# A decoder layer on one core: normalisations on ScalarE, router and expert products re-staggered at the end of the attention loop

**Profiler page.** One profiled execution on the slowest core, in us unless ns is written; L12 is line 12 of the kernel. 1 busy time (PEld: TensorE's weight loads), 2 busy tenths in 40 slices (PEclk: granted clock), 3 DMA queues, 4 the chain that ended last, 5 costly groups with the idle time before them and its releaser, 6 DMA issues.

```text
span 333.0 us, 7206 instructions
## 1 busy us (share of the span) xinstructions
PE 284.0 (85%) x2516; PEld 196.3 (59%) x2516; DVE 214.4 (64%) x874; ACT 175.7 (53%) x510; POOL 187.4 (56%) x207
## 2 busy tenths in 40 slices
PE   3985966999998589699999998898579957999997
PEld 1873444754556346467777877786354417964487
DVE  5599999999995753666755779894443650424411
ACT  3287454585553037998888886367412531133310
POOL 3058997979750223697887877884100587008800
PEclk9997899999999899999999999699789995999999
DMA  7820000000001727757476764521006700059001
GB/s 222 263 66 0 1 1 1 3 0 1 0 3 32 189 76 212 224 161 246 143 227 198 217 186 153 145 54 37 0 0 167 181 2 0 1 124 259 1 2 32
DMA packets 28262, 31.88 MB, mean 96 GB/s; under 512 B 5633, under 2 KB 20417, under 8 KB 28225
## 3 DMA queue, kind: packets, MB, share of 16 engines
q1 hardware_dynamic: 27936, 31.34, 32.1%
q10 hardware_dynamic: 288, 0.07, 0.1%
HBM read 20.94 MB, written 10.45 MB: 94 GB/s over the span
## 4 chain that ended last, share of the span: by engine, by line
PE 59%; DVE 26%; ACT 6%; POOL 5%; issue 3%; DMA 1%; POOLq 0%; DVEq 0%; ACTq 0%
PE ps L1560 9%; PE ps L1611 8%; PE ps L1594 6%; PE ps L1596 6%; DVE ps L1059 5%; PE ps L1535 5%; PE ps L1515 5%; PE ps L1380 4%; DVE ps L1062 4%; PE ps L1495 4%; PE ps L1548 4%; DVE ps L1051 4%; DVE region L1068 4%; POOL region L662 3%; ACT region L855 2%
## 5 line engine op out<-in xcount | busy, mean ns | idle before, releaser
L855 ACT ACTIVATE region<-region,nmax 128x120 f32<-128x120 f32 x128 | 49.0, 387 | 14.2 <-DVE nmax L1159 14.2
L627 POOL TENSOR_TENSOR region<-region,maskadd 128x480 f32<-128x480 f32 x32 | 41.8, 1329 | 17.5 <-DMA region<-rel_rows 17.3
L1560 PE MATMUL ps<-hvo,region 120*128 120x128 f32 x256 | 36.7, 294 | 10.5 <-DVE region L1182 10.5
L1560 PEld LDWEIGHTS ps<-hvo,region 120*128 120x128 f32 x256 | 33.3, 203 | 14.0 <-DVE region L1182 11.9
L1283 DVE TENSOR_TENSOR region<-hk,ps 128x512 f32<-128x512 f32 x28 | 19.2, 684 | 31.9 <-ACT hk L867 31.9
L662 POOL TENSOR_TENSOR region<-region,hvo 128x512 f32<-128x512 f32 x22 | 27.2, 1271 | 21.3 <-DMA hvo<-pw_rows 20.4
L867 ACT ACTIVATE hk<-ps 128x512 f32<-128x512 f32 x28 | 16.7, 596 | 38.1 <-PE ps L1596 38.1
L1611 PE MATMUL ps<-hk,region 128*128 128x128 f32 x224 | 27.9, 288 | 6.8 <-POOL region L662 6.5
L1059 DVE TENSOR_REDUCE ps<-ps 128x8 f32<-128x96 f32 x128 | 33.1, 259 | 0.0
L642 POOL TENSOR_TENSOR region<-region,rden 128x480 f32<-128x480 f32 x32 | 31.6, 987 | 2.5
L1611 PEld LDWEIGHTS ps<-hk,region 128*128 128x128 f32 x224 | 27.4, 204 | 8.2 <-POOL region L662 7.4
(11 more groups left out here) (170 smaller groups left out, 558.3 us busy)
## 6 DMA issues: line engine op xcount, KB each, us to landing
rel_rows<-region SPq DMA_DIRECT2D x32, 302.0 KB, 3.1
region<-rel_rows SPq DMA_DIRECT2D x64, 120.0 KB, 2.6
hvo<-pw_rows SPq DMA_DIRECT2D x8, 256.0 KB, 5.0
region<-in_W SPq DMA_DIRECT2D x2, 512.0 KB, 4.4
hvo<-pw_rows SPq DMA_DIRECT2D x4, 224.0 KB, 4.5
hvo<-pw_rows SPq DMA_DIRECT2D x4, 192.0 KB, 4.2
hvo<-pw_rows SPq DMA_DIRECT2D x4, 160.0 KB, 4.2
xs<-in_x SPq DMA_DIRECT2D x2, 256.0 KB, 3.6
```

What stands on the lines that cost most here:

```text
L627: nc.gpsimd.tensor_tensor(rel[:, m % 3, half, :, :].rearrange("p k (j b) -> p k j b", b=2), rel[:, m % 3, half, :, :].rearrange("p k (j b) ...
L855: ins = nc.scalar.activation(pbuf[:, k % 4, b, :], pbuf[:, k % 4, b, :], ACT.Exp, bias=nmax[:, c:c + 1], accum_out=rsum[:, c:c + 1])
L1560: ins = nc.tensor.matmul(ps[:, Y_BANK, bl * C:(bl + 1) * C], pT[:, k % 4, bl, :], hvo[:, g * GB + bl, q, place * C:(place + 1) * C], start ...
```

**Timings so far.**

- time, median of 3: 336.94 us (336.0 to 337.01)
- the profiled execution: 334.78 us, its span 333.0 us
- TensorE (PE) busy: 284.0 us, 85%
- VectorE (DVE) busy: 214.4 us, 64%
- GpSimd (POOL) busy: 187.4 us, 56%
- ScalarE (ACT) busy: 175.7 us, 53%
- the chain that ended last: PE 59%, DVE 26%, ACT 6%, POOL 5% of the span

**Reference program.**

```python
def _L0_xattn_ref(q, k, v, ...):
    ...
    out = out.reshape(Bq, Lq, D_V * N_HEADS) @ Wo + residual
    mean = out.mean(-1, keepdims=True)
    var = out.var(-1, keepdims=True)
    return (out - mean) / jnp.sqrt(var + 1e-05) * ln_g + ln_b

def _L0_ffn_ref(x, Wg, W1, W2, W3, Ws1, Ws2, Ws3):
    ...
    router = xf @ Wg
    top_logits, idx = jax.lax.top_k(router, K)
    probs = jax.nn.softmax(top_logits.astype(jnp.float32), axis=-1)
    w = jnp.zeros((n, E), x.dtype).at[jnp.arange(n)[:, None], idx].add(probs)
    h = silu(einsum('tc,ech->eth', xf, W1)) * einsum('tc,ech->eth', xf, W2)
    y = einsum('eth,ehc,te->tc', h, W3, w)
    hs = silu(xf @ Ws1) * (xf @ Ws2)
    return y + hs @ Ws3

x = x + _L0_xattn_ref(_layernorm(x), ctx_1024, ...)
x = x + _L0_ffn_ref(_layernorm(x), ...)
```

**Change tried.** The first group's two normalisations are computed on ScalarE (as the second group's already were), with the shift (minus mean times inverse root) on VectorE one step after the variance; VectorE waits for their result ahead of the multiplication. The turn of the normalised tokens goes from step 18 to the end of step 17, the router's product from step 19 to 18, and the router's small operations from steps 19 and 20 to steps 18, 19 and 20. The loop holds three units instead of five, one in each of the last three steps, and the VectorE product of each comes a step after its TensorE products. The second group's turn and router leave the first down projection: the turn stands behind unit 12, the router behind unit 13.

```diff
-        POST_AT = {HALF + 1: (0, 1, 2), HALF + 2: (3, 4, 6), HALF + 3: (7, 8, 9), HALF + 4: (10,)}
-        Z3_AT = HALF + 5
-        ROUTE_STAGES_AT = {Z3_AT + 1: (0, 1, 2, 3, 4, 5, 6), Z3_AT + 2: (7, 8, 9, 10, 11, 12)}
+        POST_AT = {HALF + 1: (0, 1, 2), HALF + 2: (4, 6), HALF + 3: (7, 8, 9)}
+        NORM_AT_STEP = {HALF + 2: 0, HALF + 4: 1}
+        Z3_AT = HALF + 4
+        ROUTE_STAGES_AT = {Z3_AT + 1: (0, 1), Z3_AT + 2: (2, 3, 4, 5, 6), Z3_AT + 3: (7, 8, 9, 10, 11, 12)}
         GATES_AT = 3
-        EARLY_UPS = {STEPS - 3: (0,), STEPS - 2: (1, 2), STEPS - 1: (3, 4)}
-        UP_EARLY = 5
-        POST_BESIDE = {5: (0, 1), 6: (2,), 7: (3,), 10: (7, 8), 11: (9,), 12: (10,)}
-        NORM_BESIDE = (8, 13)
+        EARLY_UPS = {STEPS - 3: (0,), STEPS - 2: (1,), STEPS - 1: (2,)}
+        UP_EARLY = 3
+        POST_BESIDE = {3: (0, 1), 4: (2,), 5: (3,), 8: (7, 8), 9: (9,), 10: (10,)}
+        NORM_BESIDE = (6, 11)
+        Z3_BESIDE = 12
...
 # ScalarE, in the loop
+                if s in NORM_AT_STEP:
+                    norm_out(0, NORM_AT_STEP[s], z3_ready if NORM_AT_STEP[s] else y_normed)
                 if s < NP:
                     full_out(HALVES * s)
                 if SCORES <= s < NP + SCORES:
                     exponentials(2 * (s - SCORES))
-                if s == Z3_AT:
+                if s == Z3_AT + 1:
                     z3_out(0)
...
-                if s == STEPS - 1:
-                    shares_out(0)
+                if s == Z3_AT + 2:
+                    route_exponentials(0)
                 for i in EARLY_UPS.get(s, ()):
                     gate_act(0, i)
-                if s == Z3_AT + 1:
-                    route_exponentials(0)
-
+
+            shares_out(0)
...
 # VectorE, in the loop
-                    if i and s == Z3_AT + 1:
-                        logits(0)
+                    if i == 0 and s in NORM_AT_STEP:
+                        shift(0, NORM_AT_STEP[s])
...
                 for stage in POST_AT.get(s, ()):
                     post(0, stage)
-                if s == STEPS - 1:
-                    attended(1)
-                for i in EARLY_UPS.get(s, ()):
+                if s == Z3_AT + 1:
+                    logits(0)
+                for i in EARLY_UPS.get(s - 1, ()):
                     hidden(0, i)
                 for stage in ROUTE_STAGES_AT.get(s, ()):
                     route(0, stage)
+            attended(1)
+            hidden(0, UP_EARLY - 1)
...
 # TensorE, the down projection of the first group
-                    if g == 0 and bl == 1:
-                        turn_z3(1)
                     if g == 0 and bl == GB - 1:
-                        route(1)
                         pe.wait_ge(logits_ready, NG)
...
 # TensorE, in the loop: scores(s - SCORES) ... gates() as before, then
+                if s == Z3_AT + 1:
+                    route(0)
+                if s == STEPS - 1:
+                    for i in EARLY_UPS[s]:
+                        up(0, i)
+                if s >= VALUES:
+                    for k in pair(s - VALUES):
+                        values(k)
+                if s < NP:
+                    positions(HALVES * s + 1)
                 if s == Z3_AT:
                     pe.wait_ge(hq_ev, NP - SCORES)
                     turn_z3(0)
...
+            turn_shares(0)
             for i in range(UP_EARLY, UNITS):
                 up(0, i)
+                if i == Z3_BESIDE:
+                    turn_z3(1)
+            route(1)
             down(0)
```

More of the change, by code:

```diff
@@ L665, in _ @@
             scale_hidden(0, 0)
-            pool.wait_ge(y_normed, GB)
+            pool.wait_ge(y_normed, B)
             nc.gpsimd.tensor_tensor(qn[:, GB:B, :], qn[:, GB:B, :],
@@ L867, in gate_act, with norm_out @@
                 nc.scalar.activation(gact[:, u % 3, :], ps[:, up_bank(u), :], ACT.Silu).then_inc(act_ready, 1)
-            def norm_out(stage, ready):
+            def norm_out(g, stage, ready):
                 src = xs if stage else qn
-                act.wait_ge(shift_ready, stage + 1)
-                for b in range(GB, B):
+                act.wait_ge(shift_ready, 2 * g + stage + 1)
+                for b in range(g * GB, (g + 1) * GB):
                     nc.scalar.activation(qn[:, b, :], src[:, b, :], ACT.Identity, scale=rs[:, b:b + 1],
-                                         bias=nmr[:, stage, b - GB:b - GB + 1]).then_inc(ready, 1)
+                                         bias=nmr[:, stage, b % GB:b % GB + 1]).then_inc(ready, 1)
             def shares_out(g):
@@ L912, in _ @@
                 if i == NORM_BESIDE[0]:
-                    norm_out(0, y_normed)
+                    norm_out(1, 0, y_normed)
                 if i == NORM_BESIDE[1]:
-                    norm_out(1, z3_ready)
-            z3_out(1)
+                    norm_out(1, 1, z3_ready)
+                if i == Z3_BESIDE:
+                    z3_out(1)
             route_exponentials(1)
@@ L1183, in turned_out, with shift @@
                                       ).then_inc(pT_ready, 1)
-            def shift(stage):
-                dve.wait_ge(rs_ready, 5 + stage)
-                nc.vector.scalar_tensor_tensor(nmr[:, stage, :], mv[:, GB:B, 0], -1.0, rs[:, GB:B],
+            def shift(g, stage):
+                bs = slice(g * GB, (g + 1) * GB)
+                dve.wait_ge(rs_ready, 3 + 2 * g + stage)
+                nc.vector.scalar_tensor_tensor(nmr[:, stage, :], mv[:, bs, 0], -1.0, rs[:, bs],
                                                ALU.mult, ALU.mult).then_inc(shift_ready, 1)
@@ L1200, in post @@
                     variance(b0, b1)
-                elif stage == 3 and g:
-                    shift(0)
                 elif stage == 3:
-                    normalise(qn, qn, b0, b1, 3)
+                    shift(g, 0)
                 elif stage == 4:
-                    settle()
+                    dve.wait_ge(y_normed, GB)
                     own(nc.vector.tensor_tensor(qn[:, b0:b1, :], qn[:, b0:b1, :],
@@ L1221, in post @@
                     variance(b0, b1)
-                elif stage == 10 and g:
-                    shift(1)
                 elif stage == 10:
-                    normalise(qn, xs, b0, b1, 4, z3_ready)
+                    shift(g, 1)
             def logits(g):
@@ L1644, in _ @@
                     hq_project(s + 1)
-                if s == Z3_AT + 1:
-                    route(0)
                 if SCORES <= s < NP + SCORES:
@@ L1658, in _ @@
                     turn_z3(0)
[L1659 to L1674, removed]
+                if s < STEPS - 1:
+                    for i in EARLY_UPS.get(s, ()):
+                        if i == 0:
+                            pe.wait_ge(ld["up"], 16 * UP_LOADS)
+                            pe.wait_ge(full_ev, 2 * HALVES * NP)
+                            pe.wait_ge(logits_ready, 1)
+                        up(0, i)
+            turn_shares(0)
             for i in range(UP_EARLY, UNITS):
                 up(0, i)
+                if i == Z3_BESIDE:
+                    turn_z3(1)
+            route(1)
             down(0)
```

**Outcome.** The kernel now needs 4.3% less time.

The changed kernel takes 322.48 us, median of four runs (319.54 to 322.84), against 336.98 us (336.0 to 337.73) before: 14.5 us less, a ratio of 0.957 with a 95% interval of 0.9522 to 0.9617.

A forecast was written before the change was run, and what follows sets the result against it. No engine was taken as full: waits among TensorE, VectorE and ScalarE, then GpSimd's scalings, bound the kernel. Last values 7 to 10 us sooner and 1.7 us off the projection made about 10.5 us: 326.5 us, range 322.5 to 331.5.

The forecast's parts named there:

- TensorE's stands: Last attention-loop steps: TensorE waits of 4.60 and 2.35 us for copies of turned shares; 6 of 6.95 us idle would go.
- a unit that moves behind the last values: End of the attention loop: one expert unit, two pairs of 0.86 us, moves behind the last value product, gaining 1.7 us.
- The down projection: First down projection: the second group's turn (0.85 us) and router leave it, gaining 1.7 us.
- the slow start: Start of the down projection, held back to 277.16: it begins at a low clock, 3.78 us for 16 matmuls.
- The router a step earlier: Earlier step: router's product holds TensorE until ScalarE copies the turned tokens behind four exponentials, 1 to 2 us back.
- The normalisations on ScalarE: Attention loop: normalisation (2.23 us) leaves VectorE; the next step waits partly for ScalarE, 1 us allowed for this.
- The step behind the loop: Behind the loop: first shares and GpSimd's scalings follow the earlier last values; the moved unit hides under the scalings.
- the last values end 7 to 10 us sooner: End of the attention loop: the prediction's stated total for how much sooner the last values end, some 7 to 10 us.

**Why the prediction was too small.**

**The main cause.** The gain comes from the expert units at the end of the attention loop: three instead of five, and VectorE's product of each a step behind its TensorE products and Silu. Put into the kernel before by itself, this took it from 336.38 to 324.23 us, 12.2 us of the 14.5, and the loop's last three steps (19 to 21) from 28.42 to 17.20 us. Both halves are needed: with the first two products put back into the step of their units and nothing else the changed kernel took 330.13 us, with five units in the loop 329.32, against 322.48. The router's exponential, which went ahead of the first Silu with the units, doesn't carry the gain alone, as it kept its new place in both of these kernels; what it adds was not measured. The mechanism is an engine that works its queue in order: a product that waits for a Silu at the head of VectorE's queue holds back the copies that TensorE needs next.

**TensorE's stands, counted without what follows them.** This is the step that failed. The prediction took 6 us of the 6.95 us in which TensorE stood in steps 20 and 21, and 1.7 us for a unit that moves behind the last values, 7.7 us in all; steps 19 to 21 became 13.1 us shorter (28.42 to 15.36). The mechanism was right: the copies that TensorE waited for came free, and the stands were nearly all removed (0.35 us is left, so 6.6 us gone). What was left out is the low clock behind each stand. In TensorE's timeline before, behind the stand of 4.60 us and the eight value matmuls that end it at 237.15 us:

```profile
238.57 1.91 PE L1594 MATMUL ps<-qT,region 128*128 128x512 f32 x2
240.28 1.43 PE L1596 MATMUL ps<-qT,region 128*128 128x512 f32 x2
241.55 1.06 PE L1560 MATMUL ps<-hvo,region 120*128 120x128 f32 x8
242.44 1.02 PE L1594 MATMUL ps<-qT,region 128*128 128x512 f32 x2
243.30 1.02 PE L1596 MATMUL ps<-qT,region 128*128 128x512 f32 x2
```

Eight value matmuls and the unit behind them took 4.40 us there (237.15 to 241.55) and 2.61 right after (241.55 to 244.16). Behind the stand of 2.35 us the same work, with a turn of 0.11 us in it, took 4.49 (247.55 to 252.04). So the clock cost 1.8 us behind each of the two stands, 3.6 together, and TensorE was granted 0.88 of full speed over these steps before and 1.00 after. The stands, the clock and the unit make 11.9 us. The other 1.2 us go with the router's first work, its product of 1.06 us above all, which the change puts into the step before: with it put back, the three steps took 17.20 us, 1.84 more.

**The down projection.** The prediction took 1.7 us out of it, the turn and the router of the second group; it became 4.1 us shorter. Those two and the waits beside them were 1.9 us. The other 2.2 us are the clock: its 112 matmuls took 14.94 us before and 12.77 after. This is the same omission once more: the prediction quoted the slow start (16 matmuls in 3.78 us) and then left it out of its sum. Moving turn and router alone gave 1.2 us (335.18 against 336.38) and did not bring the clock back, and neither did the units alone: TensorE's stand ahead of the projection was 3.12 us there, and the first 16 matmuls took 3.78 us again. With all parts together the stand is 1.50 us instead of 6.54 and the clock is full. The stand alone doesn't settle it: with the first two products in the step of their units it was also 1.50 us, and the first 4 us of the projection ran at 0.60 of full speed. What decides between these two was not tried, so why the clock came back here stays open.

**The router a step earlier.** The prediction charged 1 to 2 us for TensorE waiting at the router's product; the step that took it in, step 18, became 5.4 us longer (4.28 to 9.67): 2.98 us of wait for ScalarE's copy, queued behind four exponentials, and then value matmuls at the low clock (16 in 3.46 us, against 2.05 at full clock in step 20). With the router put back into its old step and all else changed, the kernel took 317.55 us, 4.9 us less than with the change whole by the medians, 3.2 by the traces. The shares that the router feeds were ready at 240.25 us and turned only at 245.49, behind the last values, so its earlier start had nothing to gain.

**The normalisations on ScalarE.** Charged at 2.23 us gained and 1 us given back; the steps from 14 to 17 became 2.6 us shorter (21.83 to 19.27). The direction came, the size was about half. The charge was for one normalisation, and the second left VectorE too; before, it stood in step 17:

```profile
218.74 1.78 DVE L953 TENSOR_SCALAR qn<-xs,mv,rs 128x128 f32<-128x128 f32 x4
```

A part of the 2.6 us is again the clock, 0.73 over steps 16 and 17 before and 1.00 after; how much of it was not measured apart. With the normalisations left where they were and only the units changed, steps 14 to 17 took the same 21.83 us as before. With the router moved up beside them and nothing else, the kernel took 337.92 us, so these parts together gain nothing: the router's wait eats what the normalisations give.

**The step behind the loop.** The prediction let GpSimd's scalings follow the first shares and take the gain on to the projection. That held: from the last addition of attention to the projection it is 24.02 us before and 23.26 after, although the unit that moved is now in this stage.

Added up, the errors partly cancel. The terms above make 9.1 us (1.2 + 7.7 - 1.5 + 1.7). The forecast took 10.5: it let the last values end 7 to 10 us sooner, where its terms give 6.9 to 7.9, so 1.4 us of it have no term behind them. That the time missed the range by only 0.02 us is luck in part, since without this surplus the forecast would have been 1.4 us farther off. On the 9.1 us come 5.4 us for the last steps, 2.4 for the projection, 1.4 for the normalisations and 0.8 behind the loop, less 3.9 us for the router: 15.2, against 15.1 between the traces.

The clock in these stretches is one of the two levels of the chip, 1.2 and 2.4 GHz: at the start of the projection 16 matmuls took 3.78 us at the lower before and 1.83 at the higher after. The Trainium skill, "TensorE: Matmul & The Clock Gate", section "What's actually happening", says that the throttled state is the default and that activity releases it; the traces agree as far as they go: the clock fell behind stands of 4.60 and 2.35 us before, of 2.98 us in the step that took in the router, and of 3.79 us with the first two products put back, and it was 1.00 over the last three steps of the changed kernel, where these had gone. Shorter stands don't tell: in step 16 before the change it fell behind one of 1.45 us and one of 0.75, in step 17 of the changed kernel it stayed full behind one of 1.43.

**What to carry to other kernels.**

Before an operation goes into a queue that others depend on, see what it waits for: one that waits at the head holds all that is behind it, and a lag of one step frees the queue, as long as the buffers (here two pairs of PSUM banks) reach over the lag. Count a stand of TensorE with the matmuls behind it, by their durations in the trace against later ones of the same shape: here the clock added 3.6 us to 6.95 us of stands. And work that is moved earlier has to have a reader that waits for it; the router's shares had 5.2 us of slack, and its place cost 3.2 us by the traces and 4.9 by the medians.

**What the runs showed of the hardware.**

Some small VectorE operations took several times as long while GpSimd scaled. Here are some of the second group's router stages after the change, in VectorE's timeline, and below them GpSimd's scalings of that time:

```profile
270.09 1.30 DVE L1246 TENSOR_TENSOR rt<-rt 128x32 f32<-128x32 f32 x1
271.43 0.19 DVE L1248 TENSOR_REDUCE rt<-rt 128x4 f32<-128x32 f32 x1
271.53 1.08 DVE L1249 COPY rt<-rt 128x32 f32<-128x32 f32 x1
```

```profile
261.50 11.07 POOL L664 TENSOR_TENSOR region<-region,hvo 128x512 f32<-128x512 f32 x9
```

The same comparison took 0.18 us and the copy 0.17 in the kernel before, where GpSimd stood. One such operation lasted about as long as one scaling (1.23 us from one to the next), while the reduction between them took 0.19. The Trainium skill, "GPSIMD Engine Reference", section "8. Key points", says that GpSimd shares its SBUF interfaces with VectorE, with contention for VectorE instructions that have two SBUF inputs or run in a 2-port mode; the trace agrees, 1.30 us for the comparison with two inputs and 0.19 for the reduction with one. The copy has one input too and took 1.08; in which mode it ran, no run shows. It cost nothing here: the shares were ready at 275.08 us and turned at 278.87.

The same instructions ahead of the change also ran at different clocks in the two traces (32 matmuls in 4.64 us and in 5.82), which moved all that follows by 2.8 us. Differences of one or two microseconds between kernels like these are better counted from a common operation shortly ahead of the change.
